# Neighbourhood attention on one core: longer lags, a bias table, and the loads and stores of a band moved between steps and queues

## The edit

- The ring of scores, probabilities and maxima grows from four to seven, and the lags behind the scores grow: cast 1 to 2 steps, transposes 4 to 6, the copy out of PSUM 4 to 5, values 6 to 8, scaling 8 to 10, store 10 to 12.
- The two stores of a tile are issued in two successive steps. The attention result lies in tile order in memory; the input of the residual is given in the same order, and the output is reordered outside.
- The 196 keys of a window are ordered as two halves of 14 rows x 7 columns, in the scores, the bias and the value loads.
- The bias is copied once into a table with one flat row of 196 for each class of band and tile column (12 copies by VectorE, 24 by GpSimd).
- The queries and the first key tile of the next band are all issued by SyncE's queue at one tile; the second key tile is issued by ScalarE's queue, at steps of its own.

```diff
-KC_ROWS = KR // 2
-CK = KC_ROWS * KCOL
+HCOL = KCOL // 2
+CK = KR * HCOL
...
         K2 = 2 * KEYS
+        RING = 7
         LANES = 2 * TQ
         PVW = 2 * HD + 2
 
...
-        s_sb = sb("b_s", [LANES, 4, K2], F32)
-        p16 = sb("b_p16", [LANES, 4, 2 * K2 + 32], F16)
+        s_sb = sb("b_s", [LANES, RING, K2], F32)
+        p16 = sb("b_p16", [LANES, RING, 2 * K2 + 32], F16)
         pt_sb = sb("b_pt", [CK, 4, 8, LANES], F16)
-        neg_max = sb("b_neg_max", [LANES, 4, 2], F32)
+        table = sb("b_table", [LANES, 3, 3, HP, KEYS], F32)
+        neg_max = sb("b_neg_max", [LANES, RING, 2], F32)
...
-        grid = attn.rearrange("(b h w) c -> b h w c", b=B, h=H)
+        tiles = attn.rearrange("(b n q) c -> b n q c", b=B, q=TQ)
...
-        CAST_LAG, READ_LAG, T_LAG, EVAC_LAG, V_LAG = 1, 4, 4, 4, 6
-        NORM_LAG, FREE_LAG, STORE_LAG = 8, 9, 10
+        CAST_LAG, T_LAG, EVAC_LAG, V_LAG = 2, 6, 5, 8
+        NORM_LAG, FREE_LAG, STORE_LAG = 10, 11, 12
...
+        def spread_bias(engine, r_cls):
+
+            y = row_offset((0, 1, BANDS - 1)[r_cls]) + WIN - 1
+            for t_cls, t in enumerate((0, 1, COLS - 1)):
+                xx = key_col(t) - t * QC + WIN - 1
+                for hp in range(HP):
+                    last = engine.tensor_copy(
+                        table[:, r_cls, t_cls, hp, :].rearrange("p (a r w) -> p a r w", a=2, r=KR),
+                        bias[:, hp, y:y + KR, xx:xx + KCOL].rearrange("p r (a w) -> p a r w", a=2))
+            return last
+
+        def k_part(src, s, r0, h):
+            return src[:, 2 + h, bass.ds(s * H * W + r0 * W, KR * W)].rearrange("(h d) n -> d h n", d=HD)
+
+        def q_part(src, s, r, h):
+            return src[:, h, bass.ds(s * H * W + r * BAND, BAND)].rearrange("(h d) n -> d h n", d=HD)
...
-                def load_k(s, r0, rows):
-                    for dst, row, h, src in rows:
-                        sp.dma_start(dst[row:row + 32, s, :, :],
-                                     src[:, 2 + h, bass.ds(s * H * W + r0 * W, KR * W)].rearrange("(h d) n -> d h n", d=HD)
-                                     ).then_inc(band_in[s], 16)
-
...
+                def load_k(s, r0):
+                    for h in range(2):
+                        for part, src in enumerate((qk_hi, qk_lo)):
+                            row = 64 * h + 32 * part
+                            sp.dma_start(k_st1[row:row + 32, s, :, :], k_part(src, s, r0, h)).then_inc(band_in[s], 16)
+
+                def load_q(s, r):
+                    for h in range(2):
+                        for row in (64 * h, 64 * h + 32):
+                            sp.dma_start(q_st1[row:row + 32, s, :, h, :], q_part(qk_hi, s, r, h)).then_inc(band_in[s], 16)
+                        sp.dma_start(q_st2[32 * h:32 * h + 32, s, :, h, :], q_part(qk_lo, s, r, h)).then_inc(band_in[s], 16)
...
-                def load_part(s, r, r0, part):
-
-                    if part in (0, 1):
-                        load_k(s, r0, k_rows[3 * part:3 * part + 3])
-                    elif part in (2, 3):
-                        load_q(s, r, q_rows[3 * part - 6:3 * part - 3])
-                    elif isinstance(r, int):
+                def load_half(s, r, r0):
+
+                    load_k(s, r0)
+                    load_q(s, r)
+                    if isinstance(r, int):
                         load_mask(s, r)
...
                 def load_v(s, t, r0):
                     for j in range(2):
-                        sp.dma_start(v_st[:, t, j, :],
-                                     v_grid[s, bass.ds(r0 + j * KC_ROWS, KC_ROWS), key_col(t):key_col(t) + KCOL, :]
-                                     ).then_inc(v_in[t], 16)
+                        at = key_col(t) + j * HCOL
+                        sp.dma_start(v_st[:, t, j, :], v_grid[s, bass.ds(r0, KR), at:at + HCOL, :]).then_inc(v_in[t], 16)
...
-                            if r_next is not None and 1 <= t <= 5:
-                                if t == 1:
-                                    sp.wait_ge(qk_used, s + 1)
-                                load_part(s, r_next, r0_next, t - 1)
+                            if r_next is not None and t == 1:
+                                sp.wait_ge(qk_used, s + 1)
+                                load_half(s, r_next, r0_next)
...
                             mm = pe.matmul(ps_s[:, j % 4, u * KEYS:(u + 1) * KEYS],
                                            q[0:rows, s, hp].rearrange("p h (q t) -> p t (h q)", t=COLS)[:, t, :],
                                            k[0:rows, s, hp, :].rearrange("p (r w) -> p r w", w=W
-                                                                         )[:, :, key_col(t):key_col(t) + KCOL],
+                                                                         )[:, :, key_col(t):key_col(t) + KCOL
+                                                                           ].rearrange("p r (a w) -> p a r w", a=2),
                                            start=q is q_st1, stop=q is q_st2)
...
-                def values(j, signal=None):
+                def values(j, signals=()):
...
-                            if u == 0 and i == 0 and signal is not None:
-                                last.then_inc(signal, 1)
+                            if u == 0 and i < len(signals):
+                                last.then_inc(signals[i], 1)
...
+                        if first and 4 <= k < T_LAG:
+                            pe.wait_ge(m_ok, 2 * (k - 4) + 2)
...
-                            values(va, qk_used if band_done else None)
+                            values(va, (qk_used, qk_used2) if band_done else ())
...
-                def bias_and_max(j, u, off):
+                spread_bias(dve, 0).then_inc(first_ok, 1)
+                dve.wait_ge(first_ok, 1)
+
+                def bias_and_max(j, u, r_cls):
                     t, hp = j // SPT % COLS, 2 * (j % SPT) + u
-                    y, xx = off + WIN - 1, key_col(t) - t * QC + WIN - 1
+                    t_cls = 0 if t == 0 else (2 if t == COLS - 1 else 1)
                     dve.wait_ge(s_ok, j + 1)
                     dve.tensor_tensor_reduce(
-                        out=s_sb[:, j % 4, u * KEYS:(u + 1) * KEYS].rearrange("p (r w) -> p r w", w=KCOL),
-                        in0=ps_s[:, j % 4, u * KEYS:(u + 1) * KEYS].rearrange("p (r w) -> p r w", w=KCOL),
-                        in1=bias[:, hp, y:y + KR, xx:xx + KCOL], scale=-1.0, scalar=3.0e38, op0=ALU.add, op1=ALU.min,
-                        accum_out=neg_max[:, j % 4, u:u + 1]).then_inc(m_ok, 1)
+                        out=s_sb[:, j % RING, u * KEYS:(u + 1) * KEYS], in0=ps_s[:, j % 4, u * KEYS:(u + 1) * KEYS],
+                        in1=table[:, r_cls, t_cls, hp, :], scale=-1.0, scalar=3.0e38, op0=ALU.add, op1=ALU.min,
+                        accum_out=neg_max[:, j % RING, u:u + 1]).then_inc(m_ok, 1)
...
-                pair(row_offset(0), True, False)
+                pair(0, True, False)
+                dve.wait_ge(table_ok, 1)
                 with dve.Fori(1, BANDS - 1):
-                    pair(row_offset(1), False, False)
+                    pair(1, False, False)
+                pair(2, False, True)
...
-                def store(r, n):
-                    act.wait_ge(o_out, 1)
-                    act.sem_inc(o_out, -1)
+                    p = s_sb[:, j % RING, u * KEYS:(u + 1) * KEYS]
+                    act.activation(p, p, ACT.Exp, bias=neg_max[:, j % RING, u:u + 1], scale=-1.0).then_inc(p_ok, 1)
+
+                def store(r, n, h):
+                    if h == 0:
+                        act.wait_ge(o_out, 1)
+                        act.sem_inc(o_out, -1)
                     s, t = n // COLS, n % COLS
-                    for h in range(2):
-                        act.dma_start(grid[s, bass.ds(r * QR, QR), t * QC:(t + 1) * QC, h * 128:(h + 1) * 128],
-                                      o_sb[h * TQ:(h + 1) * TQ, t].rearrange("p a d -> p (a d)")
-                                      ).then_inc(stored[t], 16)
-
-                def pair(r, first, last):
+                    act.dma_start(tiles[s, bass.ds(r * COLS + t, 1), :, h * 128:(h + 1) * 128
+                                        ].rearrange("a q c -> (a q) c"),
+                                  o_sb[h * TQ:(h + 1) * TQ, t].rearrange("p a d -> p (a d)")
+                                  ).then_inc(stored[t], 16)
+
+                def load_second(s, r0, h):
+                    act.dma_start(k_st2[32 * h:32 * h + 32, s, :, :], k_part(qk_hi, s, r0, h)).then_inc(band_in[s], 16)
+
+                def pair(r, r0, r0_next, first, last):
                     used = 0
-                    for k in range(STEPS + (STORE_LAG + 1 if last else 0)):
+                    for k in range(STEPS + (STORE_LAG + 2 if last else 0)):
                         if k < STEPS:
                             for u in range(2):
                                 exponential(k, u)
```

(86 more changed lines are left out.)

21 lines of the change are left out of this document (4 added, 17 removed).

## The computation

```python
qkv = qkv.reshape(B, H, W, 3, NH, d).transpose(3, 0, 4, 1, 2, 5)
q, k, v = qkv[0] * scale, qkv[1], qkv[2]
kw = k[:, :, ri[:, :, None, None], ci[None, None, :, :], :]
vw = v[:, :, ri[:, :, None, None], ci[None, None, :, :], :]
attn = jnp.einsum('bnhwd,bnhiwjd->bnhwij', q, kw) + bias[None]
a = jax.nn.softmax(attn.reshape(B, NH, H, W, K * K), axis=-1).reshape(B, NH, H, W, K, K)
out = jnp.einsum('bnhwij,bnhiwjd->bnhwd', a, vw)
```

## Where the time went without the edit

| | us |
|---|---|
| median of three runs | 1309.96 |
| lowest and highest run | 1307.02, 1315.01 |
| the profiled execution, its own time | 1307.57 |
| its span in the trace | 1305.7 |
| TensorE busy over the span | 1138.7 (87%) |
| VectorE busy | 902.7 (69%) |
| ScalarE busy | 631.4 (48%) |
| GpSimd busy | 736.9 (56%) |

### Profiler output for the unedited kernel

How to read it: one execution, slowest core, us unless ns; L and a number is a source line. 1 busy time by engine, 2 the same in 40 slices (tenths; PEclk the granted TensorE clock), 3 DMA queues, 4 the chain that set the end, 5 groups by cost and what they waited for, 6 DMA issues and landing times. The chain is left out here.

```text
span 1305.7 us, 38313 instructions
## 1 busy us (share of the span) xinstructions
PE 1138.7 (87%) x12145; PEld 962.3 (74%) x12146; DVE 902.7 (69%) x3155; ACT 631.4 (48%) x1306; POOL 736.9 (56%) x792
## 2 busy tenths in 40 slices
PE   4899638889988879877099999999999999999995
PEld 2666537888888768766078888888888888888884
DVE  7888448889888867878166666666666666666662
ACT  3566538888888766655033333333333333333331
POOL 5312136566665533777536666666666666666655
PEclk9999859999999989986599999999999999999998
DMA  7887687776767639996503222323333223233322
GB/s 180 239 259 233 202 183 186 189 184 181 184 174 192 182 89 342 344 348 233 176 10 52 47 48 46 50 42 49 50 50 49 47 46 50 43 49 50 50 47 29
DMA packets 152234, 169.85 MB, mean 130 GB/s; under 512 B 14334, under 2 KB 144014, under 8 KB 151766
## 3 DMA queue, kind: packets, MB, share of 16 engines
q1 hardware_dynamic: 114852, 131.53, 35.9%
q0 software_dynamic: 21920, 29.38, 13.6%
q10 hardware_dynamic: 15394, 8.12, 2.6%
HBM read 108.36 MB, written 65.49 MB: 133 GB/s over the span
## 5 line engine op out<-in xcount | busy, mean ns | idle before, releaser
L1542 ACT ACTIVATE e_gf<-e_ps_h,keep_b 128x256 f32<-128x256 f32 x448 | 212.1, 474 | 414.7 <-PE e_ps_h L1489 414.7
L1489 PE MATMUL e_ps_h<-e_xt,w1s 128*128 128x256 f16 x2688 | 323.2, 275 | 5.5 <-PEq L1481 3.8
L1489 PEld LDWEIGHTS e_ps_h<-e_xt,w1s 128*128 x2688 | 247.5, 98 | 74.2 <-issue 40.2
L1504 PE MATMUL e_ps_y<-w2s,e_g_hi 128*128 x1792 | 296.4, 273 | 0.0
L897 POOL TENSOR_TENSOR b_p<-b_s,b_p 128x392 f16<-128x392 f32 x196 | 182.9, 933 | 125.0 <-DVE b_p L769 121.2
L1504 PE MATMUL e_ps_y<-w2s,e_g_lo 128*128 x896 | 244.2, 273 | 0.0
L1442 POOL DMA_INDIRECT out<-e_y,e_xg x112 | 182.7, 1631 | 78.2 <-POOLq L1439 44.5
L1565 DVE TENSOR_TENSOR e_g_lo<-e_gf,e_g_hi 128x256 f16<-128x256 f32 x448 | 207.5, 463 | 15.5
L1504 PEld LDWEIGHTS e_ps_y<-w2s,e_g_hi 128*128 128x128 f16 x1792 | 173.1, 98 | 19.0
L852 ACT ACTIVATE b_s<-b_s,b_neg_max 128x196 f32<-128x196 f32 x392 | 158.4, 455 | 20.3 <-DVE b_neg_max L750 19.9
L1563 DVE CAST e_g_hi<-e_gf 128x256 f16<-128x256 f32 x448 | 145.6, 325 | 23.4 <-ACT e_gf L1542 23.4
(11 more groups left out here) (144 smaller groups left out, 1579.3 us busy)
## 6 DMA issues: line engine op xcount, KB each, us to landing
b_v<-v_rows SPq DMA_DIRECT2D x196, 99.5 KB
e_xg<-slots SPq DMA_DIRECT2D x56, 273.0 KB, 2.8
b_k<-qk_hi SPq DMA_DIRECT2D x56, 196.0 KB
a_w_in<-in_w SPq DMA_DIRECT2D x16, 512.0 KB, 3.9
c_w_in<-in_w SPq DMA_DIRECT2D x16, 512.0 KB, 9.5
v_rows<-a_v SPq DMA_DIRECT2D x14, 455.0 KB, 6.5
a_x<-in_x SPq DMA_DIRECT2D x14, 448.0 KB, 6.0
qk_hi<-a_o_hi SPq DMA_DIRECT2D x14, 448.0 KB, 4.6
```

The lines of the kernel that those rows point to most:

```text
L1489: mm = pe.matmul(ps_h[:, hc % 4, 0:ST], w1s[:, bass.ds(e, 1), w, a:a + 128].rearrange("p a n -> p (a n)"), xt[:, s, :, 2 * p + k, :], star ...
L1504: mm = pe.matmul(ps_y[:, s, h * C:(h + 1) * C], g[:, s, hc, h * 128:(h + 1) * 128], w2s[:, bass.ds(e, 1), w, a:a + C].rearrange("p a n -> ...
L1542: act.activation(gf[:, hc % 4, :], ps_h[:, hc % 4, 0:ST], ACT.Gelu, bias=b1_sb[:, bass.ds(e * HC + hc, 1)], scale=1.0 / WSCALE).then_inc(g ...
```

## A guess before measuring

No single engine was full in stage B; VectorE's own work set the floor. Of 12.6 + 13.2 = 25.8 us of waits 21 counted, less about 3 for drain, plus about 2: net 20 us, so 1290 us, range 1277 to 1307.

## Timing with the edit

Change in run time: -1.2%.

The changed kernel takes 1294.51 us in the median of four runs (1292.07 to 1297.97); the kernel before took 1311.15 over the four runs now to hand. The ratio is 0.9875, with a 95% interval of 0.9835 to 0.9916: 16.6 us less. The profiled execution took 1292.07 us, with a span of 1290.2.

A forecast was written before the change was run, and what follows sets the result against it.

The forecast's parts named there:

- all three waits that it counted: Stage B: ScalarE held by two stores in one step, VectorE's 12.6 us for exponentials, and 13.2 us for scores.
- the sum: Stage B, by VectorE's own work as floor: 25.8 us of waits, four fifths counted, net 20 us; ScalarE's gaps not added.
- 21 were counted: Stage B: four fifths of VectorE's 25.8 us of named waits were expected to go, 21 us.
- The stores: ScalarE, stage B: second store delays the copy, most of 34.0 us; one store's 0.62 us fits behind 0.81 us of exponentials.
- The cast lag: VectorE, stage B: a lag of two steps takes most of the 12.6 us that casts wait for exponentials.
- The late bands: VectorE, stage B: 13.2 us of waits for scores, mainly from late queries and keys; loads issued at once come earlier.
- the 25.8 us of waits named: VectorE, stage B: 12.6 us of waits for exponentials plus 13.2 us for scores.
- the 14.4 us before the first scores: Start of stage B: VectorE's wait for the first scores, part of 27.6 us; the table's copies should fit into it.
- Its way to the other side: Score matmuls slower by keys in runs of 7, TensorE 86% busy, ScalarE's added key loads: 1325 us; slower by over 1%, 0.10.
- two more steps of drain: Stage B: two more steps of drain cost about 3 us.
- Its step of about 1.4 us: Stage B: 196 steps of about 1.4 us each, some 280 us, a tenth or more lost to waits between engines.

## Review

### Why the prediction was right, and where it was off

The forecast was 1290 us, 20 us less, within 1277 to 1307 and most likely faster by over 1%. Measured were 1294.5 us, 16.6 us less (ratio 0.9875, 0.9835 to 0.9916). The time and the direction were right; all three waits that it counted went, though one of them not by the lag alone that it was put down to, and the sum left out SyncE's queue and the lengthening of VectorE's casts. That it came so near is in part luck: VectorE's idle time fell by 33.8 us where 21 were counted, and its own work, taken as fixed, grew by 14.6.

**The main cause is the load part: SyncE's queue handed out loads almost without a break, so that it set the pace, and the queries and keys of the next half, spread among the values, came late.** In the kernel before, SyncE waited 11.0 of 240 us, and a half of a band (seven tiles) took its queue 21.1 us in the mean; it is 19.8 in the changed kernel. With the loads alone put back as before, and the rest of the change in place, the attention stage took 295.8 us and the kernel 1310.7: all of the gain was gone. With only the two loads of the second key tile back on SyncE's queue, the stage took 288.7 us against 275.2, and the kernel 1305.5; the two issues take 0.96 us, 13.4 us over the fourteen halves. The queries and first keys landed no later after their issue for it (4.0 to 4.4 us against 4.7 to 5.7), which leaves the time of handing out; when the values land, the traces do not tell. The Trainium skill's page "DMA: Bandwidth & Descriptors", section "Issuing engines are not separate DMA queues", says that starting transfers from several engines saves only the time it takes to initiate them, "which is usually small relative to the DMA itself". The trace agrees that this is what was saved; but it was not small here, since in the half of the kernel before that was followed, 14 value loads of 0.8 us of queue time and 13 others filled 17.7 of 18.7 us.

**It is not sufficient.** The load part alone on the kernel before brought the stage from 294.4 to 286.9 us. With the two stores of a tile in separate steps as well it was 281.9 us. With table, key halves and tile order in memory besides it was 276.1, and 282.5 with these but the old order in memory. That the last part belongs to the order rests on one profile of each; the kernel times, 1297.6 us in the old order and 1293.2 in the new, have overlapping intervals as ratios to the kernel before. Two limits stood at nearly one height: SyncE's queue, and ScalarE held by the stores. Putting both stores back into one step, with the long lags and all else changed, cost the stage only 3.7 us and the kernel nothing; doing the loads alone gave 7.5 of 19.2. The 20.6 us that putting the loads back cost can hold more than the loads' own part: the value loads, slower to hand out since the change (815 ns against 776), then fill the same queue, and from 201 to 470 us TensorE spent about 31 us at a granted clock of 1.2 GHz, where it spent 10 in the kernel before and none in the changed one. Neither was taken apart. In the changed kernel SyncE's queue is full again, beside a VectorE busy for 267 of 275 us.

**The stores.** The prediction read the 0.56 us before a copy as the second store's issue and not the transposes that the view names. That was right: with the stores split, beside the new loads, the stage became 5.0 us shorter (the kernel 4.3), and the casts' wait fell from 15.7 to 2.1 us. But the prediction called such gaps most of the 34.0 us that the copies waited, and they were about half: the split took 13.6 of 29.9 us (195 to 450 us), and with the old lags and the rest of the change 12.4 us are left, where the long lags leave 5.5. None of this entered the sum.

**The cast lag: one way of two.** The prediction took VectorE's 12.6 us of waits for exponentials to be removed by a cast lag of two steps. With both stores back in one step (in tile order) and the long lags kept, the casts waited 0.4 us, so a lag of two can do it. But it was not needed. With the ring of four and every lag as before, and the rest of the change in place, the casts wait 2.3 us and the stage takes 276.1 us against 275.2. The exponentials had come late because ScalarE stood behind its stores. Beside the split stores, longer lags are worth 0.9 us, which one profile each cannot tell from nothing; the kernel took 1293.2 us with the old lags.

**The late bands: right in kind.** The prediction put 13.2 us of VectorE's waits for scores down to queries and keys that came late. These waits did go, and more than lateness stood behind them: in the changed kernel with all loads of a half on SyncE's queue, issuing them together gave 7.1 us of the stage (295.8 to 288.7), and taking two of them off the queue 13.5 more (288.7 to 275.2).

**The sum by VectorE: a term was missing.** The sum took VectorE's own work as fixed. Its idle time fell by 33.8 us, more than the 25.8 us of waits named, but its casts rose from 396 to 511 ns in the mean, 22.4 us over 196. With GpSimd's subtraction cut to 16 columns they took 346 ns, so it is GpSimd that holds them. In the timeline of the changed kernel (VectorE and GpSimd, 329 to 332 us) GpSimd's subtraction ends at 330.79, and a cast that starts at 330.35 and ought to take 0.36 us ends at 331.01:

```profile
329.86 0.93 POOL L934 TENSOR_TENSOR b_p<-b_s,b_p 128x392 f16<-128x392 f32 x1 [0.60 <-DVE b_p L783]
330.35 0.66 DVE L783 CAST b_p<-b_s 128x392 f16<-128x392 f32 x1
```

The Trainium skill's page "SBUF — State Buffer", section "SBUF: two separate sides", tells of a pair of ports that GpSimd shares with VectorE's operations in a two-port mode: whichever starts first has it for its whole instruction, and the other blocks. The trace agrees in kind, with the cast ending 0.22 us after the subtraction; in which mode the cast ran, no run here shows. The lengthening cost little of the gain: with the short casts the stage became only 3.9 us shorter still, and TensorE then stood before the value matmuls. Most of the lengthening had filled time in which VectorE would have waited for another engine.

**The table and the rival.** The prediction let the copies into the bias table fit into the 14.4 us before the first scores, and they did (11.1 us of it are left). Its way to the other side, slower score matmuls by keys in runs of 7, did not come: a score matmul takes 274 ns in the mean, and took 271. Its 1325 us for that case had no working. The stage began half a us to 3 us later (185.5 to 187.2 us) in every run with the second key tile on ScalarE's queue than in those with it on SyncE's (183.9 to 185.0).

The 3.4 us between forecast and result are of the size of what came after the stage: 2.7 us given back between its end and the experts, and 1.9 at its start. Neither was taken apart. The 3 us that the prediction put down for two more steps of drain can't be found: with the short lags the stage was 0.9 us longer, not shorter. Its step of about 1.4 us was a little short (294.4 us over 196 steps are 1.50), which did not enter the sum.

### What to carry to other kernels

Read the queue that issues the transfers like an engine: add up the issue times of one period of the loop, and if they fill it, an engine's "wait for scores" can be a queue's wait, and moving two small issues to another queue can be worth more than deeper buffers, as it was here (13.5 us of the stage against 0.9). When several limits stand at nearly the same height, undoing one part says what it is needed for and doing one part alone says how far it suffices, and the two numbers differ (here 20.6 and 7.5 us for the loads). A wait can be taken away at its source or covered by a longer lag; where the source goes, the lag gives nothing more, so look at the engine behind the wait first.

### What was not expected of the hardware

- A store of 64 pieces of 512 bytes took ScalarE's queue 0.62 us with two strides in memory and 0.48 us in tile order. The stage was 6.4 us shorter with tile order, in one profile of each; that the order is the cause, and the shorter issue its way, is not shown.
- A value load of 14 rows x 7 columns took SyncE's queue 815 ns, and one of 7 rows x 14 columns 776, for the same bytes: 196 of them add 7.6 us to the fullest queue. What the changed kernel would take with the old key halves was not run.
- VectorE's bias-and-maximum takes 359 ns from the flat table and took 360 from rows of 14 inside a larger array: the layout of that operand costs nothing here.
